# Reordering the prologue of an attention kernel: constants first, the first keys made and stacked ahead of the queries

### Which function is being tuned?

```python
# x: (8, 256, 32, 32) float32; per image C = 256 channels, L = 1024 positions
x = _L0_conv_ref(x, ...)                  # group norm, attention, residual
t = _to_tokens(x)
t = t + _L1_attn_ref(_ln_t(t), ...)       # linear attention with rotary turn
t = t + _L1_ffn_ref(_ln_t(t), ...)        # Haar transform, feed-forward, inverse

def _L0_conv_ref(x, gn_w, gn_b, w_qkv, b_qkv, w_proj, b_proj):
    xn = group_norm(x, 32 groups) * gn_w + gn_b
    q, k, v = split(w_qkv @ xn + b_qkv)             # 8 heads of 32 channels
    weight = softmax(q^T k / sqrt(32), axis=queries)
    a = weight @ v
    return x + w_proj @ a + b_proj
```

### What was edited?

The constants needed early and the parameters are loaded ahead of the first image and have a semaphore of their own; TensorE's warm-up, the group means, GpSimd's statistics and ScalarE's first normalisation wait for them and not for the weights, for which only the projections and VectorE's scaling wait. The warm-up behind the group means has 20 matmuls in place of 18. The prologue's tiles have a list of their own, `FIRST_TILES`: first key half, both query halves, second key half, both value tiles. The first key half's pieces of heads 0 to 2 are stacked ahead of the queries, two rows of each head on the sync queue and two on GpSimd's; head 3's four are on ScalarE's. The queries follow head by head, rows 0 and 1 on the sync queue, rows 2 and 3 on GpSimd's. The waits on the split parts follow the new order. Everything behind the first scores is as before.

```diff
@@ -153,9 +153,10 @@
 
 
 BANK = banks()
-LISTS = {"prologue": claimed(PE_AHEAD), "first": claimed(FOLD_AT, PE_NEAR, PE_AHEAD),
+FIRST_TILES = [("gn", 0), ("pk0", 0), ("pq0", 0), ("pq0", 1), ("pk0", 1), ("pv0", 0), ("pv0", 1)]
+LISTS = {"prologue": FIRST_TILES, "first": claimed(FOLD_AT, PE_NEAR, PE_AHEAD),
          "steady": claimed(PE_POST, PE_NEAR, PE_AHEAD), "last": claimed(PE_POST, PE_NEAR), "epilogue": claimed(PE_TAIL)}
-BEFORE = {"first": "prologue", "steady": "steady", "last": "steady", "epilogue": "last"}
 BANK[("w1", 0)], BANK[("w1", 1)] = 0, 1
 for _tile in LATER_STEPS:
     BANK[_tile] = BANK[("fc2", 0)]
...
+SPLIT = [("pq0", 0), ("pq0", 1), ("pk0", 0), ("pk0", 1), ("pq1", 0), ("pq1", 1), ("pk1", 0), ("pk1", 1)]
+def nth_split(b, tile):
+    if b == 0 and tile in SPLIT[0:4]:
+        return [t for t in FIRST_TILES if t in SPLIT].index(tile)
+    return SPLIT.index(tile)
 
 
 AHEAD = {"gn": 1, "pq0": 1, "pk0": 1, "pv0": 1, "pq1": 0, "pk1": 0, "pv1": 0}
...
@@ -355,11 +363,9 @@
         r_ch_done = sem("r_ch_done")
         out_done = sem("out_done")
 
-        EARLY_LOADS, LATE_LOADS = 3 * DMA, 5 * DMA
-        FIRST = (6, 6, 4, 2)
+        CONST_LOADS, EARLY_LOADS, LATE_LOADS = 2 * DMA, DMA, 5 * DMA
         LACK = 16 * DMA
 
         READ = {
...
@@ -410,6 +413,8 @@
             elif done_units is not None:
 
                 eng.wait_ge(scores_ready, done_units)
+            else:
+                eng.wait_ge(lo_done, 4)
             cols = slice(half * HALF, half * HALF + HALF)
             signal = k_stacked_b if half else k_stacked_a
             for h in range(HG):
...
@@ -417,21 +422,22 @@
                     eng.dma_start(k_st[D * row:D * row + D, h, cols].bitcast(F32),
                                  part[D * h:D * h + D, cols].bitcast(F32)).then_inc(signal, DMA)
 
-        def stack_first_q(eng, heads, signals):
-            eng.wait_ge(lo_done, 2)
-            for h in heads:
-                for row, part in enumerate((hi, hi, lo, lo)):
-                    eng.dma_start(q_st[0][D * row:D * row + D, h, :].bitcast(F32),
-                                 part[D * h:D * h + D, :].bitcast(F32)).then_inc(signals[h], DMA)
         def stack_first_k(eng, pieces, signals):
 
-            eng.wait_ge(lo_done, 4)
+            eng.wait_ge(lo_done, 1 + nth_split(0, ("pk0", 0)))
             for h, row in pieces:
                 part = (hi_first, lo_first, hi_first, lo_first)[row]
                 eng.dma_start(k_st[D * row:D * row + D, h, 0:HALF].bitcast(F32),
                              part[D * h:D * h + D, 0:HALF].bitcast(F32)).then_inc(signals[h], DMA)
+        def stack_first_q(eng, rows, signals):
+            eng.wait_ge(lo_done, 1 + nth_split(0, ("pq0", 1)))
+            for h in range(HG):
+                for row in rows:
+                    part = (hi, hi, lo, lo)[row]
+                    eng.dma_start(q_st[0][D * row:D * row + D, h, :].bitcast(F32),
+                                 part[D * h:D * h + D, :].bitcast(F32)).then_inc(signals[h], DMA)
 
         def turn_q(eng, b, n):
 
...
@@ -495,17 +501,17 @@
                 sp.dma_start(out_v[b][:, c], final[:, c, :]).then_inc(stored, DMA)
 
             def prologue():
+                for dst, src in ((con[:, 0:EARLY], consts[:, 0:EARLY]), (par[:, :], params)):
+                    sp.dma_start(dst, src).then_inc(const_in, DMA)
                 for c in range(NC):
                     sp.dma_start(xg[:, c, :], x_v[0][:, c]).then_inc(x_first[c], DMA)
-                for dst, src in ((con[:, 0:EARLY], consts[:, 0:EARLY]), (par[:, :], params),
-                                 (w_qkv[:, :, :], wqkv_t)):
-                    sp.dma_start(dst, src).then_inc(early_in, DMA)
+                sp.dma_start(w_qkv[:, :, :], wqkv_t).then_inc(early_in, DMA)
                 for dst, src in ((con[:, EARLY:CONST_W], consts[:, EARLY:CONST_W]), (fc1_nat, fc1_t),
                                  (w_qk[:, :, :], wqk), (w_proj[:, :, :], wproj_t), (w2[:, :, :], fc2_t)):
                     sp.dma_start(dst, src).then_inc(late_in, DMA)
 
+                stack_first_k(sp, [(h, row) for h in range(3) for row in (0, 1)], first_stacked)
                 stack_first_q(sp, (0, 1), first_stacked)
-                stack_first_k(sp, ((0, 0), (0, 1), (1, 0), (1, 1), (3, 0), (3, 1)), first_stacked)
                 stack_k(sp, 0, 0, 1)
 
             def body(kind, i, post, ahead):
...
@@ -545,19 +551,23 @@
         def _(pe):
             def claim(kind, i, tile):
 
-                before, earlier = tile_before(kind, tile)
+                before, earlier = tile_before(kind, i, tile)
                 if before is None:
                     return
                 signal, per_image, after = READ[before[0]]
-                pe.wait_ge(signal, per_image * image_of(i - earlier, before) + after(before[1]))
+                b = image_of(i - earlier, before)
+                here = 1 + nth_split(b, before) if before in SPLIT else after(before[1])
+                pe.wait_ge(signal, per_image * b + here)
 
             def scores(i, s):
 
                 g, j, h = s // PHASE, s % PHASE // HG, s % HG
                 if first_k(i, g):
                     if j == 0:
-                        pe.wait_ge(first_stacked[h], FIRST[h] * DMA)
-                        pe.wait_ge(first_stacked_pool[h], (8 - FIRST[h]) * DMA)
+                        pe.wait_ge(first_stacked[h], (4 if h < 3 else 2) * DMA)
+                        pe.wait_ge(first_stacked_pool[h], (4 if h < 3 else 2) * DMA)
+                        if h == 3:
+                            pe.wait_ge(first_stacked_act, 4 * DMA)
                 elif s % PHASE == 0:
                     pe.wait_ge(q_stacked, 16 * DMA * (2 * i + g + 1) - LACK)
                     pe.wait_ge(k_stacked_a, 16 * DMA * (2 * i + g + 1) - LACK)
...
@@ -754,13 +764,13 @@
 
             def prologue():
 
-                pe.wait_ge(early_in, EARLY_LOADS)
+                pe.wait_ge(const_in, CONST_LOADS)
                 warm_up(8)
-                pe.wait_ge(weights_ready, 1)
-                for tile in claimed(PE_AHEAD):
+                for tile in FIRST_TILES:
                     pre_tile("prologue", -1, tile)
                     if tile[0] == "gn":
-                        warm_up(18)
+                        warm_up(20)
+                        pe.wait_ge(weights_ready, 1)
                 scores(0, 0)
 
             def body(kind, i, post, ahead):
...
@@ -893,18 +903,19 @@
             def pre_slot(i, tables, s):
                 for tile in due(s, *tables):
                     if tile[0] == "apply":
-                        if not first_c1(i + 1, tile[1]):
-                            gn_apply(i + 1, tile[1])
+                        gn_apply(i + 1, tile[1])
                     else:
                         high_part(i, tile)
 
             def prologue():
-                act.wait_ge(early_in, EARLY_LOADS)
+                act.wait_ge(const_in, CONST_LOADS)
                 act.activation(act_warm[:, :], const("eps")[:, 0:1], ACT.Exp)
+                gn_apply(0, 0)
                 act.wait_ge(weights_ready, 1)
-                for s in range(UNITS):
-                    pre_slot(-1, [ACT_AHEAD], s)
-                stack_first_k(act, [(2, row) for row in range(4)], first_stacked)
+                for tile in FIRST_TILES:
+                    if tile in SPLIT:
+                        high_part(-1, tile)
+                stack_first_k(act, [(3, row) for row in range(4)], [first_stacked_act] * HG)
 
             def body(kind, i, post, ahead):
                 for s in range(UNITS):
...
@@ -976,7 +987,7 @@
                 name, half = tile
                 g, b = int(name[2]), image_of(i, tile)
                 is_k = name[1] == "k"
-                dve.wait_ge(hi_done, 8 * b + 4 * g + (2 if is_k else 0) + half + 1)
+                dve.wait_ge(hi_done, 8 * b + nth_split(b, tile) + 1)
                 cols = slice(half * HALF, half * HALF + HALF)
                 hi_from, lo_to = (hi_first, lo_first) if is_k and first_k(b, g) else (hi, lo)
                 dve.scalar_tensor_tensor(out=lo_to[:, cols], in0=bank(tile)[:, :],
...
@@ -1170,8 +1181,12 @@
                 dve.tensor_scalar(param("bq"), param("bq"), float(D) ** -0.5, None, ALU.mult).then_inc(weights_ready, 1)
                 dve.tensor_scalar(par_elu[:, 0, :], param("bqk"), -1.0, None, ALU.mult)
                 dve.tensor_scalar(par_elu[:, 1, :], param("bqk"), 1.0, None, ALU.add)
-                for s in range(UNITS):
-                    pre_slot(-1, [{k: v for k, v in DVE_AHEAD.items() if k not in ("stats", "moments")}], s)
+                gn_group(0)
+                for tile in FIRST_TILES[1:]:
+                    if tile in SPLIT:
+                        low_part(-1, tile)
+                    else:
+                        values(-1, tile)
 
             def body(kind, i, post, ahead):
                 for s in range(UNITS):
...
@@ -1311,11 +1326,11 @@
```

(14 more changed lines are left out.)

### What does the profiler show before the change?

One profiled execution on the slowest core, in us unless ns is written; L12 is line 12 of the kernel. 1 busy time (PEld: TensorE's weight loads), 2 busy tenths in 40 slices (PEclk: granted clock), 3 DMA queues, 4 the chain that ended last, 5 costly groups with the idle time before them and its releaser, 6 DMA issues.

```text
span 1457.6 us, 21670 instructions
## 1 busy us (share of the span) xinstructions
PE 1228.9 (84%) x7724; PEld 621.8 (43%) x7724; DVE 993.8 (68%) x1607; ACT 878.9 (60%) x1457; POOL 468.6 (32%) x623
## 2 busy tenths in 40 slices
PE   5777799788987898889997899888988899979856
PEld 4423344444444444444444444444544444434343
DVE  2566587856878487766877568794878668784561
ACT  1556567665775667665774657656676657756412
POOL 2001016520364006530164203650065302650360
PEclk9798899999999999999999999999999999999977
DMA  7142315333242233432242232522243333310111
GB/s 250 31 117 62 80 32 106 71 85 98 62 108 60 55 83 86 89 87 78 66 80 78 63 99 61 114 55 56 81 92 84 87 81 71 76 50 15 35 24 44
DMA packets 51355, 111.27 MB, mean 76 GB/s; under 512 B 15505, under 2 KB 15761, under 8 KB 50993
## 3 DMA queue, kind: packets, MB, share of 16 engines
q1 hardware_dynamic: 48576, 100.85, 28.6%
q0 software_dynamic: 2480, 8.78, 2.0%
q10 hardware_dynamic: 192, 0.26, 0.1%
HBM read 21.75 MB, written 8.39 MB: 21 GB/s over the span
## 4 chain that ended last, share of the span: by engine, by line
PE 49%; DVE 24%; ACT 8%; issue 6%; SPq 5%; DMA 4%; POOL 2%; DVEq 0%; ACTq 0%; POOLq 0%
DVE negmax L937 11%; PE ps_s L570 11%; PE ps_o L585 11%; ACT probs L805 5%; PE work L716 4%; PE work L597 4%; PE work L721 4%; PE work L658 4%; PE work L644 4%; SPq L417 3%; PE work L609 3%; DVE ln_st L1002 3%; DVE tok L1013 3%; DMA xg<-in_x 2%; DVE t L1087 1%
## 5 line engine op out<-in xcount | busy, mean ns | idle before, releaser
L937 DVE TENSOR_REDUCE negmax<-ps_s 128x1 f32<-128x1024 f32 x512 | 619.7, 1214 | 294.1 <-PE ps_s L570 292.4
L805 ACT ACTIVATE probs<-ps_s,negmax 128x1024 f32<-128x1024 f32 x512 | 570.3, 1114 | 375.4 <-DVE negmax L937 369.9
L570 PE MATMUL ps_s<-q_st,k_st 128*128 128x512 f32 x1024 | 418.1, 494 | 118.0 <-ACT probs L805 106.5
L570 PEld LDWEIGHTS ps_s<-q_st,k_st 128*128 128x128 f32 x1024 | 171.0, 197 | 368.8 <-ACT probs L805 226.1
L585 PE MATMUL ps_o<-probs,v_scaled 128*32 128x512 f32 x2048 | 264.5, 637 | 5.1 <-POOL v_scaled L1213 5.1
L1213 POOL TENSOR_TENSOR v_scaled<-v_tok,rsums 128x128 f32<-128x128 f32 x128 | 51.3, 401 | 613.9 <-DVE rsums L943 613.9
L597 PE MATMUL work<-xg,w_qkv 128*128 128x512 f32 x256 | 122.9, 604 | 1.5 <-DVE t L1087 1.5
L585 PEld LDWEIGHTS ps_o<-probs,v_scaled 128*32 128x32 f32 x2048 | 56.1, 115 | 143.8 <-issue 131.4
L658 PE MATMUL work<-ln_ch,w_qk 128*128 128x512 f32 x232 | 110.6, 599 | 8.0 <-DVE k_ch L1113 8.0
L1272 POOL TENSOR_TENSOR x<-x,csum 128x1024 f32<-128x1024 f32 x45 | 106.7, 2370 | 3.2
L805 ACT ACTIVATION_READ_ACCUMULATOR probs<-ps_s,negmax 128x1 f32 x512 | 99.6, 195 | 0.0
(11 more groups left out here) (143 smaller groups left out, 1383.2 us busy)
## 6 DMA issues: line engine op xcount, KB each, us to landing
q_st<-hi SPq DMA_DIRECT2D x124, 128.0 KB, 2.4
q_st<-lo SPq DMA_DIRECT2D x124, 128.0 KB, 2.4
k_st<-hi SPq DMA_DIRECT2D x240, 64.0 KB, 2.0
k_st<-lo SPq DMA_DIRECT2D x240, 64.0 KB, 2.0
x<-in_x SPq DMA_DIRECT2D x8, 1024.0 KB, 5.0
out_x<-ln_ch SPq DMA_DIRECT2D x16, 512.0 KB, 2.8
xg<-in_x POOLq DMA_DIRECT2D x7, 1024.0 KB, 7.1
t<-shared SPq DMA_DIRECT2D x64, 64.0 KB, 2.3
```

The costliest lines, as they stand in the source:

```text
L570: mm = pe.matmul(ps_s[s % 2][:, half * HALF:half * HALF + HALF], k_st[:, h, j * P:j * P + P], q_st[g][:, h, half * HALF:half * HALF + HALF ...
L805: act.activation(probs[:, j % 2, h, :], ps_s[s % 2][:, :], ACT.Exp, bias=negmax[:, s % 4:s % 4 + 1], accum_out=sums[:, j % 2, h:h + 1]).th ...
L937: dve.tensor_reduce(negmax[:, s % 4:s % 4 + 1], ps_s[s % 2][:, :], AX_X, ALU.max, negate=True)\
```

### How long did it take before?

| what | value |
|---|---|
| time, median of 3 runs | 1459.22 us (1455.28 to 1461.02) |
| the profiled execution | 1459.43 us, span 1457.6 us |
| busy: PE, VectorE (DVE), ScalarE (ACT), GpSimd (POOL) | 84%, 68%, 60%, 32% |
| L839 ACT `hi` 128x512, mean | 683 ns |
| L982 DVE `lo` 128x512, mean | 748 ns |
| issue to landing, 0 to 48 us, q_st pieces of 128 KB (sync queue) | 4.8 us (`hi`), 6.2 us (`lo`) |
| the same, GpSimd's queue | 4.2 us (`hi`), 5.2 us (`lo`) |
| granted TensorE clock, mean over the span | 0.944 |

### What happened to the run time?

Run time stayed within half a per cent, down by 0.46%.

With the whole change the kernel takes 1450.77 us (median of 19 runs, 1444.33 to 1459.28) against 1458.13 us before (19 runs). The ratio is 0.9954 with an interval of 0.9937 to 0.9971, so 6.7 us of 1458 (4.2 to 9.2): (1 - 0.9954) x 1458.13. The profiled execution took 1452.78 us, its span 1451.0 us.

A forecast was written before the change was run, and what follows sets the result against it. Up to the first softmax one serial chain, no engine's throughput, was taken to set the time. First scores 10.4 us earlier plus about half a microsecond of clock gave 1459.2 - 11 = 1448 us, range 1443 to 1453.5 us.

The forecast's parts named there:

- the same work that only shifts: Everything behind the first scores: same work in the same order, shifted earlier, 1459.2 - 11 = 1448 us.
- the first scores start earlier: First softmax, head 0: scores start 10.4 us earlier, with the first key half made first and constants loaded early.
- the first projection at 14.3 us: Prologue: warm-up and group means no longer wait for the weights, so the first projection starts 3.3 us earlier.
- the first scores at 27 us: Head 0: query pieces land at about 26 us, TensorE reaches the scores at about 27 us.
- the later heads keep up: Heads after head 0: they need 0.5 MB every 2 us, which the queues move; value tiles give slack.
- The class given 0.82: Whole kernel: chance 0.82 of faster, against 0.16 for within half a per cent and 0.02 for slower.

### Why was the prediction right in the time and wrong in its reasons?

**The main cause of the measured gain.** The kernel became 6.7 us faster (4.2 to 9.2), and the larger part of it, 3.8 us (1.3 to 6.3), has nothing to do with the first softmax. The change puts 20 matmuls in place of 18 into a warm-up. Those alone, added to the kernel before, gave 1452.49 us against 1456.14 us beside it, a ratio of 0.9974. They move every later instruction in TensorE's stream, and with that a stall of 4.2 us in the fifth image is gone, and a loss of clock behind it. A step of scores is told here by VectorE's maximum of it, 64 to an image: from the 257th maximum to the 321st the kernel before took 174.5 and 173.5 us in two traces at a granted clock of 0.95 and 0.96, the changed one 167.4 and 167.3 us at 0.98, the one with the two matmuls alone 167.1 us at 0.98. The 257th itself came at 688.8 and 687.1 us before and at 689.2 and 685.2 us after, so that of the lead in the traces nearly all comes in the fifth image. The profile counts two matmuls for each of the program's. All three traces with 7724 matmuls have the stall (3.4 to 4.2 us), the eight with 7728 or 7736 have none over 1.3 us there. It does not go by when the fifth image begins: that was 681.9 to 688.8 us with the stall and 678.5 to 689.2 us without it. What its absence is worth isn't one number: in the eight the fifth image took 166.7 to 170.7 us. The prediction did not see this step at all: it took everything behind the first scores to be the same work that only shifts.

**What the stall is.** It comes while TensorE runs 128 matmuls of 32 columns in 1.4 us, at the last or the last but one, with nothing to wait for that the profile shows, and four matmuls more in the stream remove it. That fits a stream of instructions run faster than it is brought in. The page counts 62 instruction packets of 1.02 MB in all on one queue, q8, 16 KB each. For the 15448 matmuls and weight loads of the kernel that is about 66 bytes each, an estimate, by which the queue is TensorE's and the 128 short matmuls with their weight loads use up one packet. In the kernel before, q8 brings nothing from 759.5 us to the stall's begin at 770.7 us and one packet inside the stall; in the changed kernel one lands ahead of the short matmuls, which begin at 769.75 us. The rows of q8 (packets, MB, share of the engines), before from 770.7 to 774.9 us and after from 767 to 769.7 us:

```profile
q8 instruction: 1, 0.02, 1.8%
```

```profile
q8 instruction: 1, 0.02, 3.6%
```

It is so in every trace: in the three with the stall the packet goes out 0.6 to 1.6 us after TensorE has stopped, in the eight without it 1.7 to 2.4 us ahead of the short matmuls. The Trainium skill, page "Runtime: NRT & Kernel Launch", section "Instruction fetch mechanics", says that the store of instructions is refilled in blocks of 16 KiB and that crossing a boundary is mostly hidden; the packets' size agrees, but the stall that goes with a late packet here was 3.4 to 4.2 us. That the place in the stream decides is shown; that the supply of instructions is the means is inferred, from where these packets lie.

**Right: the first scores start earlier.** Loading the constants first brought the group copy to 10.04 us (13.45 us before; 10.1 us was forecast), and making the first keys first let the first scores start at 30.99 us in place of 37.37 us.

**Wrong: the first projection at 14.3 us.** It started at 16.03 us and, in a second trace, at 16.09 us, though the normalised image was ready at 13.9 us. The step that failed is the second warm-up, which the prediction let take what it took before, 4.5 us: it took 6.34 and 6.25 us, the larger part of it at the lower of the two levels of the clock. Before, it followed the first warm-up and the group means without a gap, and in the trace the clock rose with its first matmuls, at 13.7 us. Now TensorE idled 1.9 to 2.4 us between the warm-ups. In one trace the clock rose at 7.1 us, as the first warm-up ended, and fell again from 10.5 to 13.9 us; in the other it had not risen before 13.2 us. With a first warm-up of 16 matmuls and a second of 16 the clock rose within the first, the second took 3.82 us, and the projection started at 14.67 us.

**Mis-sized: the first scores at 27 us.** TensorE reached them at 28.65 us, by the step above, and then waited 2.3 us for the queries. Head 0 was taken to land 4.2 to 5.2 us after its first piece is issued, which is what single pieces took before; the scores started 7.65 us after it. Putting all queries head by head on one queue left that at 7.55 us, and over the six traces of the new order in which TensorE waited for it, it was 6.2 to 7.9 us. From 26 to 34 us the DMA engines were full at 223 to 268 GB/s, and the keys' pieces and the later heads' were under way with head 0's; that these bytes are what held it back is argued and not tested alone. The Trainium skill, page "DMA: Bandwidth & Descriptors", section "Issuing engines are not separate DMA queues", says that DMAs run on the same 16 DMA engines whichever engine starts them; the trace agrees, with a DMA share of 1.02 at 237 GB/s while three queues were at work.

**Wrong: the later heads keep up, and all behind only shifts.** Of the lead of 6.4 us, 1.6 us were left at the third scores. TensorE waited 2.9 us again for the second head, its clock had fallen to half (0.50 from 32 us), and the value tiles behind took 6.17 us (4.58 us before): 2.9 and 1.6 us of the loss. With these tiles moved ahead of the first scores, into the wait, they took 3.84 us and the third scores started at 36.35 us in place of 42.02 us. So the wait and the clock took the lead back up to there. The moved tiles did not bring a gain in the kernel's time, though: 1449.92 us is not told apart from the change's. With the new order of tiles alone the kernel took 1455.83 us, a ratio of 0.9984 (0.9964 to 1.0005): not told apart from before.

**Why the number still held.** This was luck. Forecast were 11 us, all from the first scores. What is left for that stretch is 6.7 - 3.8 = 2.9 us, about a quarter, an estimate from two differences whose intervals are 5 us wide, and the vanished stall filled up enough for 1450.77 us to lie in the range of 1443 to 1453.5 us. The class given 0.82, faster by over 0.5%, missed by little: it was 0.46%.

**What stays open.** Loading the constants first, without the new order, took 1450.95 us, 7.1 us (3.8 to 10.4) less than before, with the two extra matmuls in it. That less 3.8 us is more than the 0.3 to 1.7 us by which its third scores start earlier than in the two traces of before; the intervals allow both. The same holds for the longer first warm-up, at 1443.82 us, and the other way for the moved value tiles, which started the third scores 5.7 us earlier and gained nothing that can be told. Part of this is in the rest of the first image. From the 33rd step to the 65th the kernel before took 75.0 and 76.6 us in its two traces at a granted clock of 0.82 and 0.80, the changed one 76.6 and 76.7 us at 0.80, the moved value tiles 77.9 us at 0.78; the constants first, the longer first warm-up, the queries on one queue and the new order alone took 71.6 to 72.7 us at 0.86 to 0.88. So the clock there is worth some 3 to 5 us of a trace. But the new order alone had it in the fastest of its ten executions, and its median is not told apart from before. Whether that stretch's clock goes with the program or with the single execution, and so how much of a lead in the prologue lasts, isn't settled by these runs.

### What carries over to other kernels?

A start that shifts is worth its microseconds only if the next wait shifts too: price the bytes under way ahead of and beside the piece that ends the wait, not the latency of one piece, and see whether work that is ready fits into the wait (here it brought the third scores 5.7 us forward, but no gain in the kernel's time could be told). When a small edit moves the time by a few microseconds, compare the two traces stage by stage to the end before crediting the edit: here a change to the first 40 us gained most at 775 us. Where TensorE's stream has a run of very short matmuls, look for idle time with nothing to wait for, and try whether a few instructions more or fewer ahead of it remove it.

### What did the runs show of the hardware?

- One stall of 3.4 to 4.2 us of TensorE, at the 127th or 128th of 128 matmuls of 1.4 us together, is there or not by four matmuls in a stream of 7724.
- In the traces with that stall a 16 KB instruction packet goes out 0.6 to 1.6 us after TensorE has stopped; in the eight without it, 1.7 to 2.4 us ahead of the short matmuls.
- The second warm-up of 40 matmuls took 6.34 and 6.25 us in the changed kernel's two traces, and 4.71 us in a kernel whose TensorE program is the same up to there: the full clock came at 7.1 us and was lost from 10.5 to 13.9 us, came at 13.2 us, and came at 8.0 us and stayed. When the clock rises is not fixed by the program.
- Copies of 64 and 128 KB pieces within the core's memory filled the DMA engines at 223 to 268 GB/s; the loads from HBM ran at 423 GB/s at the same share (1.00, from 10 to 14 us).
- Two traces of the kernel before stand 1.1 us apart at the first scores, so that a lead of a microsecond can't be read from one trace each.
